# Gated cross-attention block on 8 cores: order of the peaks and of W1's subtraction, and the order at the start of the expert stage

## Chip, cores and metric

One Trainium2 chip, 8 cores, one program on all of them; no core talks to another. Each core takes 4 of the 32 sequences. The metric is the time on the device of the slowest core, in microseconds (us).

## What is computed

```python
x = x + tanh(g_xattn) * xattn(layernorm(x), ctx, ctx, mask)   # 16 heads of 8, S = D = 128
x = x + tanh(g_ffn) * ffn(layernorm(x))

# xattn: q, k, v projections with bias; scores / sqrt(8); masked; softmax; values; @ Wo.T + bo
# ffn:
h = x @ Wm + bm                       # each token -> 8 pieces ("ffn heads") of 16
t = h.reshape(-1, 16)
w = softmax(t @ expert_emb)           # 16 experts
topw, topi = top_k(w, 2)
hmid = gelu(einsum('td,edi->tei', t, W1) + b1)
eo = einsum('tei,eio->teo', hmid, W2) + b2
comb = (eo at topi * topw).sum()      # then reshape and @ Wo + bo
```

## The kernel before

It is written by hand for five engines, each with its own queue in program order; semaphores order them among each other. A core's 4 sequences (0 to 3) go in two halves of two sequences (half 0, half 1), 256 tokens each.

**First stage, attention.** For each half, k and q are projected on TensorE (`k_proj`, `q_proj`, L911 and L931) and copied out by ScalarE: `keys_high` (k in bf16, L803), `keys` (k in f32, L806), `quads` (q in bf16, four pieces of 32 rows, L809), `queries` (q in f32, L818). VectorE's `keys_apart` (L466 to L471) writes four masked copies of bf16 k into `k_diag`; `queries_apart` (L473 on VectorE, L821 on ScalarE) does so with f32 q into `q_diag`. The softmax's shift is a row maximum of a cheap bf16 score: for sequence b and quad i of heads, `peak_mask(b, i)` (L949) puts the mask bias into one of two PSUM banks, taking turns, and `peak_product(b, i)` (L959) adds the bf16 scores; VectorE's `peak(b, i)` (L446) reduces the bank to 4 maxima. A mask of the next but one peak waits for that reduction. After four peaks `max_turn(b)` (L979) transposes the maxima, and VectorE's `shift(b)` (L454) spreads them. The exact scores go into four other banks: `score_masks(b, h)` (L987), `scores(b)` (L1001, f32), `shifted(b)` (L1011, subtracts the shift). ScalarE's `exps(b, h)` (L788) takes the exponent of two banks at a time. `values_sum(b)` and `weights_sum(b)` (L1032, L1044) multiply by v and by ones; VectorE's `denominator(b)` and `attended(b)` (L492, L497) divide. `attn_out(g)` (L1047) projects half g, `residual(g)` (L502) adds it to x, `ln2_stats(g)`, GpSimd's `rstd` and `ln2(g)` normalise, `x2_turn(g)`, `h_proj(g)` and `logits(g)` lead to the router. Both halves' q, k and v, the peaks of sequences 0 and 1, and the copies are interleaved by hand in every engine's queue (L660 to L685 on VectorE, L833 to L861 on ScalarE, L1205 to L1245 on TensorE).

**W1 in three bf16 parts.** ScalarE writes `w1_off` (L848), GpSimd adds it to `w1_raw` into `w1_left` (128x1024 f32, L313), ScalarE writes `w1_off` again (L856), and GpSimd makes `w1_stk` (L333). GpSimd's queue ahead of that holds `values(0)`, the scaled bias `tbo` and `values(1)` (L296 to L311); behind it `pickb`, a memset of `h_stk`, two `residual_bias` and others (L314 to L338).

**Second stage, experts.** 32 units, n = 0 to 31. `first_product(n)` (L1127) writes two PSUM banks, ScalarE takes Gelu of them (L893, 32 times), and `second_product(k)` (L1147) multiplies the two units 2k and 2k + 1 by W2 into one of two `y_bank`s. It may write output k only when output k - 2 has been taken out of its bank, by ScalarE (`SCALAR_OUTPUTS`, L61 and L897) or by VectorE (`biased(k)`, L619). The fourth output is k = 3. The loop at L1303 issues in turn `first_product(n)`, what `behind(n)` names (L1284: the second half's `attn_out(1)`, `x2_turn(1)`, `h_proj(1)`, `logits(1)`, the gates' transposes and their spreading, `repeat_gates(k)`), and at odd n `second_product`. While the experts run, VectorE does the routing of both halves (`peak_logit`, `logits_shift`, `best_ranks`, `top_rank`, `gate_root`, `chosen`, `leave_out`, `second_ties` and others, L703 to L747) and multiplies outputs by gates (`gated_held(k)`, L624). GpSimd splits the gates and h of half 1 into bf16 parts (`share_parts`, with `h_parts(1)`, L384), adds the second layer's bias to x (`residual_bias`, L323, queued at L414) and adds pairs of gated outputs (`add_sides`, L367, queued at L423).

Of the kernel before, what the change touches and what calls it, by code (L numbers as in the profile page):

```python
# [24 lines left out]
HALVES = 2  # L25
# [5 lines left out]
IN_QUAD = HEADS // QUADS  # L31
# [5 lines left out]
FH = 8  # L37
# [8 lines left out]
UNITS = FH * SIDES  # L46
# [32 lines left out]
def build(nc, x0, pack_a, pack_b, pack_c, pack_d, pack_e, mask_q, mask_k, w1, out):  # L79
    with ExitStack() as stack:  # L80
# [195 lines left out]
        def _(pool):  # L276
# [19 lines left out]
            def values(g):  # L296

                pool.wait_ge(v_raw_ready, g + 1)
                if g == 0:
                    pool.wait_ge(xn_ready, 2)  # L300
                    pool.wait_ge(v_zero, 1)
                    pool.wait_ge(d_in, 16)
                blk = v_blk[:, g * SEQ:(g + 1) * SEQ, :, :]
                dst = bass.AP(blk.tensor, blk.offset, [list(blk.ap[0]), [4 * 32, SEQ * QUADS], [32 + DK, 4], [1, DK]])
                nc.gpsimd.tensor_tensor(dst, v_raw[:, g, :].rearrange("p (c j d) -> p c j d", j=4, d=DK),
                                        at["bv"].rearrange("p (c j d) -> p c j d", j=4, d=DK), ALU.add).then_inc(v_sb, 1)
# [2 lines left out]
            pool.wait_ge(tanh_ready, 2)  # L309
            nc.gpsimd.tensor_scalar(tbo[:, :], at["bo"], tgx[:, 0:1], None, ALU.mult).then_inc(tb_ready, 1)  # L310
            values(1)  # L311
            pool.wait_ge(w1_off_ready, 1)
            nc.gpsimd.tensor_tensor(w1_left[:, :], w1_raw[:, :], w1_off[:, :], ALU.add).then_inc(w1_left_ready, 1)  # L313
            pool.wait_ge(e_in, 16)  # L314
# [8 lines left out]
            def residual_bias(g, dst, src, bias, ready, done):  # L323

                pool.wait_ge(ready, g + 1)
                nc.gpsimd.tensor_tensor(dst.rearrange("p (b d) -> p b d", b=SEQ), src.rearrange("p (b d) -> p b d", b=SEQ),
                                        bias[:, :].unsqueeze(1).broadcast_to([P, SEQ, D]), ALU.add).then_inc(done, 1)
# [39 lines left out]
            def add_sides(g, pair):  # L367

                last = g * FH + 2 * pair + 1
                if last < HELD:  # L370
                    pool.wait_ge(rep_read, last + 1)
                else:
                    pool.wait_ge(*y_done(last))
                f = slice(2 * pair, 2 * pair + 2)
                nc.gpsimd.tensor_tensor(z[:, g, 0, f, :], z[:, g, 0, f, :], z[:, g, 1, f, :], ALU.add).then_inc(z_sum, 1)  # L375
# [35 lines left out]
            rstd(1, ve2, rs2, ln2_ve, ln2_rs)  # L411
            gate_shares(0)
            share_parts(0)
            for g in range(HALVES):  # L414
                pool.wait_ge(tb_ready, 2)
                residual_bias(g, x2[:, g, :], x2[:, g, :], tbf, x2n_ready, x2b_ready)
            second_ranks(1)
            powers(1)
            both(1)
            kept(1)  # L420
            gate_shares(1)
            share_parts(1)
            for g in range(HALVES):  # L423
                for pair in range(FH // 2 - g):
                    add_sides(g, pair)

        @block.vector
        def _(dve):
# [228 lines left out]
            def norm1(g):  # L657
                normalise(g, x_of[g], mv1, rs1, ln1_rs, xn, xn_ready)
# [8 lines left out]
            stats(1, x_of[1], bn1, mv1, ve1, ln1_bn, ln1_mv, ln1_ve)  # L667
            mask_bias(mask_ki, mask_kb, mk_in, mk_ready)
            peak(0, 0)
            norm1(1)  # L670
            peak(0, 1)
            peak(0, 2)
            queries_apart(0, (0, 1, 2))
            keys_apart(1, (0, 1))
            peak(0, 3)
            keys_apart(1, (2, 3))
            shift(0)
            peak(1, 0)
            peak(1, 1)
            peak(1, 2)  # L680
            peak(1, 3)
            peak(2, 0)
            shift(1)
            peak(2, 1)
            denominator(0)  # L685
            attended(0)
# [25 lines left out]
            attended(3)  # L712
            leave_out(0)
            peak_logit(0, 2)
            residual(1)
            ln2_stats(1)
            second_ties(0)
            second_ranks(0)
            ln2(1)
            top_rank(0, 2)  # L720
# [6 lines left out]
            logits_shift(1)  # L727
            best_ranks(1)
            top_rank(1, 1)
            gate_root(1)  # L730
            chosen(1, 1)
            leave_out(1)
            peak_logit(1, 2)
            biased(3)
            gates_copy(0)
            second_ties(1)
            gate_over(1)
# [34 lines left out]
        def _(act):  # L772
# [61 lines left out]
            keys(0)  # L834
            x_copy(0)
            v_copy(0)
            quads(0, (0,))
            queries(0)
            quads(0, (1,))
            keys(1)  # L840
            quads(0, (2,))
            keys_high(1)
            v_copy(1)
            quads(0, (3,))
            queries_apart(0, (3,))
            x_copy(1)
            act.wait_ge(w1_in, 16)
            nc.scalar.activation(w1_off[:, :], w1_raw[:, :], ACT.Copy, scale=col(C_W1A)).then_inc(w1_off_ready, 1)  # L848
            quads(1, (0, 1))
            queries(1)  # L850
            quads(1, (2,))
            exps(0, 0)
            exps(0, 1)
            quads(1, (3,))
            act.wait_ge(w1_left_ready, 1)
            nc.scalar.activation(w1_off[:, :], w1_left[:, :], ACT.Copy, scale=col(C_W1B)).then_inc(w1_off_ready, 1)  # L856
            queries_apart(1, (0, 1, 2, 3))
            exps(1, 0)
            exps(1, 1)
            exps(2, 0)  # L860
            exps(2, 1)  # L861
            act.wait_ge(x2T_ps, 1)
# [41 lines left out]
        def _(pe):  # L904
# [307 lines left out]
            k_proj(1)  # L1212
            peak_mask(0, 1)
            peak_product(0, 0)
            v_proj(1)
            peak_product(0, 1)
            peak_mask(0, 2)
            peak_product(0, 2)
            x_turn(1)
            score_masks(0, 0)  # L1220
            peak_mask(0, 3)
            peak_mask(1, 0)
            peak_product(0, 3)
            q_proj(1)
            peak_product(1, 0)
            score_masks(0, 1)
            peak_mask(1, 1)
            max_turn(0)
            scores(0)
            peak_product(1, 1)  # L1230
            shifted(0)
            peak_mask(1, 2)
            peak_product(1, 2)
            peak_mask(1, 3)
            peak_product(1, 3)
            score_masks(1, 0)
            peak_mask(2, 0)
            score_masks(1, 1)
            peak_product(2, 0)
            max_turn(1)  # L1240
            scores(1)
            peak_mask(2, 1)
            shifted(1)
            peak_product(2, 1)
# [34 lines left out]
            first_stacks()  # L1279
            values_sum(3)  # L1280
            first_product(0)
            weights_sum(3)

            def behind(n):  # L1284

                if n == 2:
                    attn_out(1)
                if n == 6:
                    x2_turn(1)
                if n == 7:  # L1290
                    h_proj(1)
                if n == 8:
                    logits(1)
                if n in GATES_AT:
                    gates_turn(GATES_AT.index(n))
                for k in REP_AT.get(n, ()):
                    repeat_gates(k)
                if n == 2 * UNITS:
                    sum_experts(0, (0,))
                if n == 2 * UNITS + 1:  # L1300
                    sum_experts(0, (1,))

            for n in range(HALVES * UNITS + Y_LAG):  # L1303
                if 0 < n < HALVES * UNITS:
                    first_product(n)
                behind(n)
                if n > Y_LAG and n % 2 == 1:
                    second_product((n - Y_LAG) // 2)
            sum_experts(1, (0, 1))
            project_first()  # L1310
            project_last()
# [92 lines left out]
```

## Time and profile before

| | us |
|---|---|
| median of 3 runs | 94.9 |
| lowest, highest | 94.66, 97.07 |
| the profiled execution | 94.73 |
| its span, first to last instruction, slowest core | 93.2 |
| its other cores' spans | 92.1 to 93.2 |

The trace is of the profiled execution, and the times in its rows run from the start of the span. What lies around the span is 94.73 - 93.2 = 1.53 us. PE is TensorE's matmul queue, PEld its weight loads, DVE is VectorE, ACT is ScalarE, POOL is GpSimd. A timeline row is: start, length, engine, line and operation, what is written and read, how many merged into the row, and in brackets how long the engine was idle ahead of it and who ended that. The granted TensorE clock of this core is 1.00 of full speed over the whole span.

### The profile page before, as it was taken

The numbers are of one execution on the slowest core, as the hardware profiler recorded it, in microseconds if no ns is written. First come the engines' busy times: TensorE is split into PE (matmuls) and PEld (weight loads), VectorE is DVE, ScalarE is ACT, GpSimd is POOL, SyncE is SP. The second block draws the span as 40 slices with busy tenths as digits, with TensorE's granted clock in tenths as the row PEclk, the third lists the DMA queues.
The fourth block names the chain that finished last, engine by engine and source line by source line (L and its number), as shares of the span: only waits on it lengthen the run. The fifth ranks groups of instructions, "written<-read, shape, count | busy, mean of one in ns | idle before, by whom it ended". The sixth has DMA issues, their size and how long they took to land.

```text
span 93.2 us, 2296 instructions; the slowest of 8 cores (92.1 to 93.2 us)
## 1 busy us (share of the span) xinstructions
PE 81.4 (87%) x701; PEld 35.4 (38%) x710; DVE 64.8 (70%) x137; ACT 61.1 (66%) x88; POOL 39.6 (42%) x54
## 2 busy tenths in 40 slices
PE   3995989479999999988969989959999999998980
PEld 1334433123566344535632223233333433332470
DVE  1039599985547789357988838999995875387840
ACT  3334799359940061157978999995999979976110
POOL 6930366983960003000000248843377899351300
PEclk9999999999999999999999999999999999999999
DMA  0979991000000000005310003260000000000003
GB/s 0 266 157 294 313 335 53 0 4 18 0 0 0 7 0 0 7 0 169 95 32 0 7 0 107 69 156 13 0 7 0 0 0 4 0 0 7 0 13 99
DMA packets 4801, 5.20 MB, mean 56 GB/s; under 512 B 326, under 2 KB 4022, under 8 KB 4662
## 3 DMA queue, kind: packets, MB, share of 16 engines
q1 hardware_dynamic: 4646, 4.85, 18.4%
q10 hardware_dynamic: 144, 0.21, 0.6%
q8 instruction: 6, 0.10, 0.4%
q14 instruction: 5, 0.04, 0.2%
HBM read 3.98 MB, written 1.05 MB: 54 GB/s over the span
## 4 chain that ended last, share of the span: by engine, by line
PE 63%; DVE 12%; issue 10%; DMA 6%; ACT 4%; SPq 1%; DVEq 1%; ACTq 0%
PE psum L1160 13%; PE psum L1143 10%; PE psum L1027 9%; PE psum L946 7%; DMA mask_qi<-mask_q 6%; PE psum L1107 4%; PE psum L1008 3%; PE psum L967 3%; PE psum L1176 2%; ACT hid L893 2%; PE psum L1018 2%; DVE k_diag L470 1%; PE psum L1050 1%; PE psum L1066 1%; DVE m_sb L452 1%
## 5 line engine op out<-in xcount | busy, mean ns | idle before, releaser
L893 ACT ACTIVATE hid<-psum 128x1024 f32<-128x1024 f32 x32 | 31.3, 1026 | 3.8 <-PE psum L1143 3.8
L1160 PE MATMUL psum<-hid,sb_e 128*32 128x512 f32 x128 | 17.0, 604 | 1.0 <-DVE prob L622 1.0
L1143 PE MATMUL psum<-h_stk,w_stk 128*128 128x512 bf16 x59 | 17.3, 381 | 0.7 <-issue 0.4
L289 POOL TENSOR_TENSOR rs<-ve,minus_half 128x2 f32<-128x2 f32 x4 | 3.0, 741 | 27.6 <-DVE ve L437 27.6
L794 ACT ACTIVATE prob<-psum 128x1024 f32<-128x1024 f32 x8 | 7.8, 1022 | 9.1 <-PE psum L1018 9.1
L452 DVE TENSOR_REDUCE m_sb<-psum 128x4 f32<-128x512 f32 x16 | 10.4, 683 | 3.4 <-PE psum L967 3.1
L375 POOL TENSOR_TENSOR w_rep<-w_rep 128x512 f32<-128x512 f32 x7 | 8.8, 1274 | 4.8 <-DVE w_rep L628 2.5
L1143 PEld LDWEIGHTS psum<-h_stk,w_stk 128*128 128x128 bf16 x64 | 4.6, 97 | 14.1 <-issue 13.5
L495 DVE RECIPROCAL rden<-psum 128x128 f32<-128x128 f32 x4 | 3.8, 958 | 3.5 <-PE psum L1027 3.5
L946 PE MATMUL psum<-mask_qb,identb 128*128 128x512 bf16 x16 | 5.9, 381 | 0.4 <-DVE m_sb L452 0.3
L628 DVE TENSOR_TENSOR w_rep<-psum,prob 128x512 f32<-128x512 f32 x8 | 5.2, 676 | 1.2 <-PE psum L1107 1.2
L1107 PE MATMUL psum<-gT,repb 128*128 128x256 bf16 x32 | 5.5, 272 | 0.3 <-DVE w_rep L634 0.3
L946 PE MATMUL psum<-mask_kb,identb 128*128 128x512 bf16 x16 | 4.7, 378 | 0.6 <-issue 0.3
L967 PE MATMUL psum<-k_diag,q_quads 128*128 128x512 bf16 x13 | 4.9, 379 | 0.2 <-issue 0.2
L909 PE MATMUL psum<-warm 128*128 128x512 bf16 x8 | 3.6, 628 | 1.6 <-DVE warm L655 1.6
L1160 PEld LDWEIGHTS psum<-hid,sb_e 128*32 128x32 f32 x128 | 2.6, 108 | 6.1 <-issue 5.8
L1008 PE MATMUL psum<-q_diag,k_full 32*128 32x512 f32 x32 | 4.6, 640 | 0.0
L628 DVE TENSOR_TENSOR w_rep<-psum,v_blk 128x512 f32<-128x512 f32 x4 | 2.7, 688 | 2.6 <-PE psum L1107 2.6
L1107 PEld LDWEIGHTS psum<-gT,repb 128*128 128x128 bf16 x32 | 3.1, 97 | 3.5 <-issue 1.0
L1027 PE MATMUL psum<-prob,v_blk 128*32 128x128 f32 x128 | 4.3, 276 | 0.0
L1027 PE MATMUL psum<-prob,sb_d 128*32 128x128 f32 x128 | 4.3, 275 | 0.0
L815 ACT ACTIVATE q_quads<-psum,sb_a 32x256 bf16<-32x256 f32 x8 | 3.7, 466 | 0.7 <-PE psum L933 0.5
(144 smaller groups left out, 143.9 us busy)
## 6 DMA issues: line engine op xcount, KB each, us to landing
sb_e<-pack_e SPq DMA_DIRECT2D x1, 1032.0 KB, 11.1
w_raw<-w SPq DMA_DIRECT2D x1, 512.0 KB, 8.6
sb_d<-pack_d SPq DMA_DIRECT2D x1, 384.0 KB, 7.9
h_scr<-h_part SPq DMA_DIRECT2D x2, 192.0 KB, 2.3
h_stk<-h_scr SPq DMA_DIRECT2D x1, 384.0 KB, 3.9
h_stk<-h_scr SPq DMA_DIRECT2D x1, 288.0 KB, 3.2
mask_qi<-mask_q SPq DMA_DIRECT2D x1, 256.0 KB, 5.3
sb_c<-pack_c SPq DMA_DIRECT2D x1, 256.0 KB, 6.2
```

Of the source, the lines that this page charges most:

```text
L375: nc.gpsimd.tensor_tensor(z[:, g, 0, f, :], z[:, g, 0, f, :], z[:, g, 1, f, :], ALU.add).then_inc(z_sum, 1)
L452: nc.vector.reduce_max(m_sb[:, b, i, 0:IN_QUAD], peak_bank[k % 2].rearrange("p (j n) -> p j n", n=S), AXX).then_inc(m_ready, 1)
L628: nc.vector.tensor_tensor(gate_rows(z, k).rearrange("p f n -> p (f n)"), rep_bank(k)[:, :], held(k), ALU.mult).then_inc(rep_read, 1)
L794: nc.scalar.activation(prob[:, b % PROB_BUFS, 2 * h:2 * h + 2, :].rearrange("p i n -> p (i n)"), psum[:, 2 * h:2 * h + 2, :].rearrange("p ...
L893: nc.scalar.activation(hid[:, n % HID_BUFS, :], psum[:, slot:slot + 2, :].rearrange("p k n -> p (k n)"), ACT.Gelu).then_inc(hid_sb, 1)
L946: mm(dst[:, :], identb[:, :], mask_tile[:, b, :].unsqueeze(1).broadcast_to([P, IN_QUAD, S]), start=True, stop=False, skip_group_check=True)
L967: mm(peak_bank[k % 2], q_quads[:, g, i, first:first + S], k_diag[:, b, :, :].rearrange("p j n -> p (j n)"), start=False, stop=True, skip_g ...
L1008: mm(score_bank[i], k_full[rows, g, first:first + S], q_diag[rows, b, :, :].rearrange("p j n -> p (j n)"), start=False, stop=False, skip_g ...
L1027: last = mm(dst[c * 32:(c + 1) * 32, :], factor(c, j), prob[:, b % PROB_BUFS, c, j * S:(j + 1) * S], start=(j == 0), stop=(j == IN_QUAD - 1))
L1107: last = mm(rep_bank(k)[:, odd * N:(odd + 1) * N], repb[:, first:first + P], gT[:, g, pair, :], start=True, stop=True)
L1143: last = mm(bank[2 * (n % 2) + k], w1_stk[:, tile * P:(tile + 1) * P], h_stk[:, g, pair, :].rearrange("p f n -> p (f n)"), start=True, sto ...
L1160: last = mm(y_bank[k % 2][t * 32:(t + 1) * 32, :], at["w2"][:, tile * 32:(tile + 1) * 32], hid[:, slot, t % 2 * 2 * N:(t % 2 + 1) * 2 * N] ...
```

## The change

Orders and waits are changed, and no operation is added, removed or resized.

1. GpSimd: `values(0)` loses its wait for `xn_ready`, `values(1)` gets one for `shift(0)`, and the subtraction into `w1_left` one for all four copies of half 1's k. The two `residual_bias` of the second layer move from behind `share_parts(0)` to behind `add_sides(1, 0)`.
2. VectorE: the four peaks of sequence 0 stand in a row, then `queries_apart`, then `norm1(1)`, then `shift(0)`. Half 1's `keys_apart` goes between and behind the peaks of sequence 1. `shift(1)` goes ahead of `peak(2, 0)`. `second_ties(0)` goes ahead of `residual(1)`, and `biased(3)` ahead of `gate_root(1)`.
3. ScalarE: the four pieces of `quads` stand together in each half; half 1's `quads` and `queries` go behind `exps(0, 1)`; `exps(1, h)` go ahead of W1's second part and half 1's `queries_apart`; `x_copy(1)` goes behind W1's first part.
4. TensorE: the peaks are reordered to match, `x_turn(1)` and `q_proj(1)` come later, and `scores(1)` ahead of `max_turn(1)`.
5. TensorE: `first_product(1)` goes ahead of `weights_sum(3)`, and `attn_out(1)` goes from ahead of `first_product(3)` to behind `second_product(0)`.

```diff
 def values(g):                                  # GpSimd
     pool.wait_ge(v_raw_ready, g + 1)
     if g == 0:
-        pool.wait_ge(xn_ready, 2)
         pool.wait_ge(v_zero, 1)
         pool.wait_ge(d_in, 16)
+    else:
+        pool.wait_ge(shifts_ready, 1)
...
 values(1)
+pool.wait_ge(diag_ready[1], IN_QUAD)
 pool.wait_ge(w1_off_ready, 1)
 nc.gpsimd.tensor_tensor(w1_left[:, :], w1_raw[:, :], w1_off[:, :], ALU.add).then_inc(w1_left_ready, 1)
...
 share_parts(0)
-for g in range(HALVES):
-    pool.wait_ge(tb_ready, 2)
-    residual_bias(g, x2[:, g, :], x2[:, g, :], tbf, x2n_ready, x2b_ready)
...
 share_parts(1)
+for pair in range(FH // 2):
+    add_sides(0, pair)
+add_sides(1, 0)
+pool.wait_ge(tb_ready, 2)
 for g in range(HALVES):
-    for pair in range(FH // 2 - g):
-        add_sides(g, pair)
+    residual_bias(g, x2[:, g, :], x2[:, g, :], tbf, x2n_ready, x2b_ready)
+for pair in range(1, FH // 2 - 1):
+    add_sides(1, pair)
...
 peak(0, 0)                                      # VectorE
-norm1(1)
 peak(0, 1)
 peak(0, 2)
+peak(0, 3)
 queries_apart(0, (0, 1, 2))
-keys_apart(1, (0, 1))
-peak(0, 3)
-keys_apart(1, (2, 3))
+norm1(1)
 shift(0)
 peak(1, 0)
 peak(1, 1)
+keys_apart(1, (0,))
 peak(1, 2)
+keys_apart(1, (1,))
 peak(1, 3)
+keys_apart(1, (2, 3))
+shift(1)
 peak(2, 0)
-shift(1)
...
 peak_logit(0, 2)
+second_ties(0)
 residual(1)
 ln2_stats(1)
-second_ties(0)
...
 top_rank(1, 1)
+biased(3)
 gate_root(1)
 chosen(1, 1)
 leave_out(1)
 peak_logit(1, 2)
-biased(3)
...
-quads(0, (0,))                                  # ScalarE
+quads(0, (0, 1, 2, 3))
 queries(0)
-quads(0, (1,))
+queries_apart(0, (3,))
 keys(1)
-quads(0, (2,))
 keys_high(1)
 v_copy(1)
-quads(0, (3,))
-queries_apart(0, (3,))
-x_copy(1)
 w1_off, first part
-quads(1, (0, 1))
-queries(1)
-quads(1, (2,))
+x_copy(1)
 exps(0, 0)
 exps(0, 1)
-quads(1, (3,))
+quads(1, (0, 1, 2, 3))
+queries(1)
+exps(1, 0)
+exps(1, 1)
 w1_off, second part
 queries_apart(1, (0, 1, 2, 3))
-exps(1, 0)
-exps(1, 1)
...
 peak_product(0, 0)                              # TensorE
+peak_product(0, 1)
 v_proj(1)
-peak_product(0, 1)
 peak_mask(0, 2)
 peak_product(0, 2)
+peak_mask(0, 3)
+peak_product(0, 3)
+peak_mask(1, 0)
+peak_product(1, 0)
+max_turn(0)
+peak_mask(1, 1)
+peak_product(1, 1)
+score_masks(0, 0)
+score_masks(0, 1)
+scores(0)
 x_turn(1)
-score_masks(0, 0)
-peak_mask(0, 3)
-peak_mask(1, 0)
-peak_product(0, 3)
-q_proj(1)
-peak_product(1, 0)
-score_masks(0, 1)
-peak_mask(1, 1)
-max_turn(0)
-scores(0)
-peak_product(1, 1)
 shifted(0)
 peak_mask(1, 2)
 peak_product(1, 2)
+q_proj(1)
 peak_mask(1, 3)
 peak_product(1, 3)
 score_masks(1, 0)
 peak_mask(2, 0)
 score_masks(1, 1)
+scores(1)
+max_turn(1)
 peak_product(2, 0)
-max_turn(1)
-scores(1)
 peak_mask(2, 1)
 shifted(1)
...
 first_product(0)
+first_product(1)
 weights_sum(3)
...
-    if n == 2:
-        attn_out(1)
...
 for n in range(HALVES * UNITS + Y_LAG):
-    if 0 < n < HALVES * UNITS:
+    if 1 < n < HALVES * UNITS:
         first_product(n)
     behind(n)
     if n > Y_LAG and n % 2 == 1:
         second_product((n - Y_LAG) // 2)
+    if n == 3:
+        attn_out(1)
```

## Rows read from the trace of the kernel before

**Rows 1.** The page: its head

```profile
span 93.2 us, 2296 instructions; the slowest of 8 cores (92.1 to 93.2 us)
```

**Rows 2.** The chain that ended last, in order of time: start, us, what

```profile
15.71 0.74 DVE k_diag L470
```

**Rows 3.** The view of tile k_diag's line: duration min/median/max in ns, start, forms

```profile
L470 DVE TENSOR_SCALAR k_diag<-k_bf,sb_a x8: 274/281/2007, 7.6 to 17.6; 128x256 bf16<-128x256 bf16 x8
```

**Rows 4.** Timeline of VectorE, 11 to 24 us

```profile
11.02 0.69 DVE L452 TENSOR_REDUCE m_sb<-psum 128x4 f32<-128x512 f32 x1 [0.92 <-PE psum L967]
...
12.14 1.28 DVE L452 TENSOR_REDUCE m_sb<-psum 128x4 f32<-128x512 f32 x2
13.34 1.38 DVE L477 TENSOR_SCALAR q_diag<-q_full,sb_a 128x256 f32<-128x256 f32 x3
...
15.64 2.61 DVE L470 TENSOR_SCALAR k_diag<-k_bf,sb_a 128x256 bf16<-128x256 bf16 x2
18.17 0.68 DVE L457 TENSOR_TENSOR shifts<-psum,sb_a 128x512 bf16<-128x512 f32 x1
...
23.20 0.68 DVE L457 TENSOR_TENSOR shifts<-psum,sb_a 128x512 bf16<-128x512 f32 x1
```

**Rows 5.** Timeline of GpSimd, W1's second and third part

```profile
15.44 2.13 POOL L313 TENSOR_TENSOR w_left<-w_raw,w_off 128x1024 f32<-128x1024 f32 x1 [0.86 <-ACT w_off L848]
...
23.34 2.13 POOL L333 TENSOR_TENSOR w_stk<-w_left,w_off 128x1024 bf16<-128x1024 f32 x1 [1.57 <-ACT w_off L856]
```

**Rows 6.** Timeline of TensorE, 11 to 26 us

```profile
11.86 0.38 PE L946 MATMUL psum<-mask_qb,identb 128*128 128x512 bf16 x1 [0.15 <-DVE m_sb L452]
...
16.32 1.14 PE L1008 MATMUL psum<-q_diag,k_full 32*128 32x512 f32 x8
19.11 0.40 PE L1018 MATMUL psum<-shifts,ones 32*128 32x512 bf16 x4 [1.64 <-DVE shifts L457]
...
24.02 0.40 PE L1018 MATMUL psum<-shifts,ones 32*128 32x512 bf16 x4
```

**Rows 7.** Timeline of ScalarE, 19 to 27 us

```profile
19.59 1.94 ACT L794 ACTIVATE prob<-psum 128x1024 f32<-128x1024 f32 x2 [2.43 <-PE psum L1018]
...
23.10 1.69 ACT L825 ACTIVATE q_diag<-q_full,sb_a 128x256 f32<-128x256 f32 x4
```

**Rows 8.** Busy time by stretch: stretch, us, PE, PEld, DVE, ACT, POOL

```profile
24.00:46.00 22.00, 20.90 (x313) 11.62 (x320) 14.66 (x32) 9.81 (x15) 3.84 (x6) 1.00 0.07 22
```

**Rows 9.** Timeline of TensorE, 45 to 68 us

```profile
45.10 0.59 PE L1143 MATMUL psum<-h_stk,w_stk 128*128 128x512 bf16 x2
...
48.41 0.68 PE L1050 MATMUL psum<-sb_d,attnT 128*128 128x128 f32 x4 [0.73 <-DVE attnT L500]
...
62.78 1.07 PE L1160 MATMUL psum<-hid,sb_e 128*32 128x512 f32 x8 [1.00 <-DVE prob L622]
...
67.28 0.38 PE L1107 MATMUL psum<-gT,repb 128*128 128x256 bf16 x2
```

**Rows 10.** Timeline of ScalarE, 45 to 70 us

```profile
47.34 1.94 ACT L893 ACTIVATE hid<-psum 128x1024 f32<-128x1024 f32 x2 [0.53 <-PE psum L1143]
...
53.61 0.39 ACT L881 COPY xT<-psum 128x256 f32<-128x256 f32 x1
...
64.54 1.94 ACT L893 ACTIVATE hid<-psum 128x1024 f32<-128x1024 f32 x2 [1.10 <-PE psum L1143]
```

**Rows 11.** Timeline of VectorE, 51 to 61 us

```profile
51.93 0.60 DVE L442 TENSOR_SCALAR xn<-x,mv,rs 128x128 f32<-128x128 f32 x2
...
59.98 0.95 DVE L559 TENSOR_TENSOR hot<-tie,top 128x256 f32<-128x256 f32 x1
```

**Rows 12.** The views of two lines of VectorE: duration min/median/max in ns

```profile
L559 DVE TENSOR_TENSOR hot<-tie,top x4: 424/472/949, 45.9 to 66.9; 128x256 f32<-128x256 f32 x4
...
L536 DVE SCALAR_TENSOR_TENSOR tie<-lg_sh,sb_e x2: 409/640/872, 44.9 to 58.0; 128x256 f32<-128x256 f32 x2
```

**Rows 13.** Timeline of GpSimd, 59 to 62 us

```profile
59.87 1.65 POOL L326 TENSOR_TENSOR x<-x,tbf 128x256 f32<-128x256 f32 x2
```

## The prediction

> **What bounds the kernel now.** I read the page's head first (span 93.2 us [rows 1]; the execution took 94.73, so 1.53 lie around it), then the chain that ended last, then the engines' timelines where the chain leaves TensorE. TensorE carries most of the chain; the change works at the places where it stands still.
>
> Place one is 15 to 19 us. The chain runs there through VectorE's `k_diag` [rows 2]. Eight such copies have a median of 281 ns and a longest of 2007 [rows 3]; the last two take 2.61 together [rows 4]. They start at 15.64, and at 15.44 GpSimd began a 2.13 us subtraction over 128x1024 f32 [rows 5]: the slow copy ends with it. Behind the copies waits `shift(0)` (18.17 [rows 4]), TensorE stands 1.64 before `shifted(0)` at 19.11 [rows 6], and ScalarE 2.43 before `exps(0)` at 19.59 [rows 7]. The reader is to see that one DVE copy holds three engines. The chain's piece at 15.71 begins as `peak(0,3)` gives its result; that peak is so late because `norm1(1)`, three `q_diag` (1.38 [rows 4]) and two `k_diag` stand between the peaks.
>
> From 24 to 46 TensorE is busy 20.90 of 22.00 us [rows 8]: it neither makes up nor loses much, so what comes earlier at 24 comes earlier at 45. Place two is the start of the experts: Gelu waits 0.53 for `first_product(1)` before 47.34 [rows 10], and TensorE 0.73 before `attn_out(1)` at 48.41 [rows 9]. Place three: `second_product(5)` waits 1.00 for VectorE's `biased(3)` until 62.78 [rows 9], and Gelu 1.10 before 64.54 [rows 10].
>
> **The first stage, step by step.** A handover costs 0.15 (the bracket at 11.86 [rows 6]). Two 512-column bf16 matmuls take 0.59 and one 0.38 [rows 9, 6], so the pitch is 0.21. Two reductions take 1.28 and one 0.69 [rows 4]: pitch 0.6.
>
> Peaks of sequence 0: the first starts at 11.02 as before, the second behind it at 11.62. The third must wait for the first's end (11.71), a handover, a mask (0.21), a product (0.38) and a handover: 12.60; the fourth starts at 13.20 and ends at 13.89, before at 15.71 [rows 2]. That is 1.8 us. ScalarE now writes q's four pieces in a row; at one in 0.5 they are ahead of the peaks, and a slower piece would cost what it takes over 0.6.
>
> VectorE then has three `q_diag` (1.38 at most, the first of them was slowed), two `xn` (0.60 [rows 11]) and `shift(0)` (0.68): over at 16.5 at the latest, before at 18.85. TensorE in that time: `max_turn(0)` from 14.05, the second peak's pair of sequence 1 and four score masks, six at 0.21, to 15.4; `scores(0)` 1.1 [rows 6] to 16.5; `x_turn(1)` 0.2. So `shifted(0)` starts at 16.7 and TensorE sets it, 2.4 earlier. ScalarE's copy of x (0.39 [rows 10], the same copy in half 1) fills the time of `shifted`, and `exps(0)` starts at 17.4, 2.2 earlier. W1's first part is over by then.
>
> What is late next: `exps(0)` 1.94 [rows 7] to 19.35, handover, two masks 0.4: 19.9; `scores(1)` 1.1: 21.0; `max_turn(1)`, now behind them, 0.3, handover, `shift(1)` 0.68, handover: `shifted(1)` at 22.3 against 24.02 [rows 6]. I take **1.75 us** for the first stage. In this sum TensorE stands 0.7 before `shifted(1)`: the new order of `scores(1)` and `max_turn(1)` takes back part of the 2.4. The bounds: 2.2 if `shifted(1)` keeps the gain of `exps(0)`; 1.2 if each of some five handovers costs 0.1 more.
>
> The other moves cost nothing here. Half 1's k copies fall between peaks that wait for TensorE (two masks, two products and `q_proj(1)`), at 0.28 each. `w1_left` now starts at about 20.1, behind the last of them, and ends at 22.2; W1's second part stands on ScalarE behind `exps(1)` at 24.6, so 2.4 us cover it, and half 1's four `q_diag` (1.69 [rows 7]) are ready at 27.5, with `scores(2)` due at 29.4 (31.2 less 1.75). GpSimd's rest of the queue ends some 3 us later than before and is due only at 34 (second normalisation). SyncE's copy of ones into `h_stk` moves from 20.2 to about 25, due at 43. The new wait of `values(1)` on `shift(0)` (16.5) holds `w1_left` behind it in GpSimd's queue, which waits longer for k's copies anyway; `values(0)` without its wait runs beside reductions.
>
> Which VectorE work must be kept clear of GpSimd? The rows show `k_diag` (SBUF to SBUF bf16) held by a factor 7, `hot` (two SBUF inputs) at 949 ns beside a `residual_bias` against 424 [rows 12, 13], and `tie` at 872 against 409. The Trainium skill, GPSIMD Engine Reference, Specifications, says the two engines share SBUF interfaces and names VectorE's 2-port modes and instructions with two SBUF inputs as those that contend. By that rule the reductions and `shift(1)`, which read PSUM, keep their times beside the moved `values(0)` and `w1_left`, and the first stage's 1.75 stands; the nearest rows agree for `shift`: 0.68 alone at 18.17, 0.68 again at 23.20 with GpSimd at work from 23.34 [rows 4, 5]. By the same rule GpSimd's splitting of gates would meet `gate_root` at its new place, which is rival two.
>
> **The expert stage**, in the old clock (the 1.75 left out). `first_product(1)` now ends 1.0 us sooner, so Gelu 1 follows Gelu 0 directly: ScalarE gains 0.53 [rows 10]. `weights_sum(3)`, and with it the last attention output, comes 0.43 later. `first_product(3)` goes at 47.8, to 48.2; `second_product(0)` 1.0 to 49.2; `attn_out(1)` 0.68 to 49.9, before 49.09 [rows 9]. The second half's chain is thus 0.8 late: `residual(1)`, statistics, GpSimd's rstd, `xn` from 52.7 to 53.3 instead of 51.93 to 52.53 [rows 11], `x2_turn(1)` with a handover of 0.2 and 0.42 to 53.95, ScalarE's copy at 54.05 instead of 53.61 [rows 10]. There ScalarE, 0.7 ahead, stands in its queue: the 0.53 is lost and **0.4 more**. If the handovers are shorter, 0.25.
>
> The fourth output. VectorE's routing chain starts with `logits(1)`, 0.4 late. With `residual_bias` (1.65 [rows 13]) moved, `hot` falls from 0.95 to 0.42: -0.53; `tie` meets another GpSimd instruction, between -0.3 and 0 (I take -0.3: GpSimd's run too is 0.8 late). `biased(3)` ends near 60.1, `second_product(5)` goes when TensorE arrives: 61.78 + 0.3 = 62.1 against 62.78. Gelu 14 follows Gelu 13 without its 1.10 of idling, at 63.75: 0.8 sooner, net of the 0.4. The next handover that VectorE sets is the fourth gate bank (`repeat_gates(3)`, 67.28 [rows 9]): the routing's -0.4 and a spare 0.1 put it at 66.75, which keeps **0.6** of it. Behind it ScalarE is dense again. `residual_bias` falls near 79 to 81, between two `add_sides` that wait for outputs anyway, due at the end (89). For this stage I take -0.6, between -0.8 and +0.4.
>
> Sum: 94.73 - 1.75 - 0.6 = 92.4 for the profiled execution; the median was 94.9, 0.17 above it. I predict **92.5 us**.
>
> **Rivals.** One, the forecast: both gains, 91.9 to 93.0.
> Two, the expert stage gives nothing: the routing stays bound by contention. GpSimd's splitting runs to 60.7; if `tie` is held by two of its instructions in a row or `gate_root` and `hot` both, each costs 0.5 [rows 12], VectorE's chain returns to the old clock, and the late `attn_out(1)` eats the rest. 94.73 - 1.75 + 0 gives 93.0, 93.1 on the median. For it: the late x2 chain puts all of it 0.8 later. Against: the widest collision, 1.65, is gone.
> Three, the first stage's gain is halved: the peaks are held by TensorE's queue, where a mask stands behind `v_proj(1)` or `q_proj(1)`, 0.2 to 0.4 each at two or three places, or ScalarE's later quads. Then the first stage gives 0.9, and the experts, halved too, 0.3: 94.9 - 1.2 = 93.7. Against: TensorE has idle time there now.
> Four, slower: ScalarE blocks at W1's second part. If `w1_left` ends later than 24.6 instead of 22.2, `q_diag` of half 1 moves with it, and from 2 us more `scores(2)` and all behind it move too. To come out slower than before it must also eat 2.35, that is end beyond 29: a subtraction held to over 8 us against 2.13. That would give 95.5. Nothing in the rows speaks for it but the sharing of the ports, from which GpSimd itself might suffer.
> Five, more than forecast: `shifted(1)` keeps 2.2 and the late x2 chain hides: 91.4 to 91.9.
> That the change doesn't do what it says is excluded: the subtraction waits by semaphore for the copies.
>
> **How the numbers follow.** Forecast 0.50, two 0.22, three 0.14, four 0.04, five 0.10. Faster by over 2% means below 93.0, and 2% is about what a measurement of this kernel can tell from no change: the forecast nearly all (0.47), five, and a fifth of two (0.05): 0.62. Slower 0.04. Within: 0.34. The range, 91.6 to 93.8, leaves out half of five, four, and the tails of two and three.
>
> **What would show it.** Right: no `k_diag` over 0.4 us; `exps(0)` at 17.2 to 17.7; `shifted(1)` at 22.1 to 22.6 with some 0.7 of idling before it; `values_sum(0)` 1.75 earlier; `attn_out(1)` behind the first `second_product`, ScalarE idle before the half 1 copy of x2; no idling of TensorE before `second_product(5)`; `hot` of half 1 at 0.42. Wrong: a DVE operation over twice its usual length in 13 to 24 or 57 to 62 us, TensorE waiting in 24 to 46 for half 1's `q_diag`, or an idle ScalarE at the spreading of the gates.

## The result

The changed kernel's median is 93.64 us (93.35 to 94.09, 4 runs), and its time is **0.987 of the time before [0.982, 0.992]**: 1.3% faster, where 92.5 us and more than 2% had been forecast. The profiled execution took 93.58 us against 94.73. The same file, run again beside the experiments, gave 0.988 [0.984, 0.992].

The page's head, kernel after:

```profile
span 92.0 us, 2296 instructions; the slowest of 8 cores (91.4 to 92.0 us)
```

The span is 1.2 us shorter than in [rows 1]. The start of a span moves a few tenths with the arrival of the inputs (the first peak's reduction starts at 10.46 to 11.15 us over all the profiles here), so I measure every kernel from two of its own events: the start of that reduction (P), and the start of the first Gelu (G). The end is the start of TensorE's last row, the output projection of half 1. Each number is a difference of starts in the timelines, in us. The profiled execution of e2_experts, one of the runs below, was slower, with its slowest core at a granted clock of 0.98; its numbers are those of core 1, at 1.00. G and the end in the kernel before, and G in after:

```profile
45.79 1.02 ACT L893 ACTIVATE hid<-psum 128x1024 f32<-128x1024 f32 x1
...
89.90 0.61 PE L1202 MATMUL psum<-sb_e,attnT 128*128 128x128 f32 x4
```

```profile
44.26 3.92 ACT L893 ACTIVATE hid<-psum 128x1024 f32<-128x1024 f32 x4
```

| kernel | P to shifted(0) | P to exps(0) | P to shifted(1) | P to G | G to copy of x2, half 1 | G to `best` | G to gates copy `gT` | G to end |
|---|---|---|---|---|---|---|---|---|
| before | 8.09 | 8.57 | 13.00 | 34.77 | 7.82 | 11.11 | 16.77 | 44.11 |
| after | 6.28 | 6.77 | 11.72 | 33.50 | 8.61 | 12.24 | 16.92 | 44.24 |
| difference | -1.81 | -1.80 | -1.28 | -1.27 | +0.79 | +1.13 | +0.15 | +0.13 |

`best` is the first reduction of half 1's routing, `gT` the first copy of spread gates on VectorE. So the first stage gave 1.27, and the expert stage nothing: it lost 0.13. How each came about stands in the timelines of after. First VectorE in the first stage:

```profile
12.29 1.29 DVE L456 TENSOR_REDUCE m_sb<-psum 128x4 f32<-128x512 f32 x2 [0.25 <-PE psum L967]
...
14.80 0.69 DVE L461 TENSOR_TENSOR shifts<-psum,sb_a 128x512 bf16<-128x512 f32 x1
...
19.55 0.47 DVE L474 TENSOR_SCALAR k_diag<-k_bf,sb_a 128x256 bf16<-128x256 bf16 x2
...
21.64 0.69 DVE L461 TENSOR_TENSOR shifts<-psum,sb_a 128x512 bf16<-128x512 f32 x1 [1.62 <-PE psum L985]
```

The fourth peak ends at 13.58, the slow pair of `k_diag` [rows 4] is a 0.47 pair, and the first shift starts at 14.80 instead of 18.17. The second shift, though, now follows 1.62 us of idling that ends with `max_turn(1)` (L985). GpSimd's subtraction starts as the copies end:

```profile
15.63 0.73 POOL L306 TENSOR_TENSOR v_blk<-hT,sb_d 128x256 f32<-128x256 f32 x1 [3.65 <-DVE shifts L461]
20.23 2.12 POOL L315 TENSOR_TENSOR w_left<-w_raw,w_off 128x1024 f32<-128x1024 f32 x1 [3.87 <-DVE k_diag L474]
```

TensorE in the same stretch:

```profile
13.84 0.30 PE L985 MATMUL psum<-sb_b,m_sb 128*128 128x128 f32 x1
...
15.60 1.14 PE L1008 MATMUL psum<-q_diag,k_full 32*128 32x512 f32 x8
16.67 0.44 PE L921 MATMUL psum<-sb_b,xn 128*128 128x128 f32 x2
17.04 0.40 PE L1018 MATMUL psum<-shifts,ones 32*128 32x512 bf16 x4
...
20.14 1.14 PE L1008 MATMUL psum<-q_diag,k_full 32*128 32x512 f32 x8
21.21 0.33 PE L985 MATMUL psum<-sb_b,m_sb 128*128 128x128 f32 x1
22.48 0.40 PE L1018 MATMUL psum<-shifts,ones 32*128 32x512 bf16 x4 [0.51 <-DVE shifts L461]
```

And the places of the expert stage where TensorE had waited [rows 9], with the one where it waits now:

```profile
47.86 0.71 PE L1050 MATMUL psum<-sb_d,attnT 128*128 128x128 f32 x4
...
52.37 0.41 PE L921 MATMUL psum<-sb_b,xn 128*128 128x128 f32 x2 [1.38 <-DVE xn L446]
...
60.95 1.06 PE L1160 MATMUL psum<-hid,sb_e 128*32 128x512 f32 x8
...
65.80 0.38 PE L1107 MATMUL psum<-gT,repb 128*128 128x256 bf16 x2 [0.20 <-DVE w_rep L632]
```

Neither the 0.73 ahead of `attn_out(1)` nor the 1.00 ahead of the fourth output is left. In their place TensorE stands 1.38 us before `x2_turn(1)` (52.37), a wait that the kernel before does not have: the late `attn_out(1)` has made half 1's `xn` late. The fourth output stands 60.95 - 44.26 = 16.69 behind G, against 62.78 - 45.79 = 16.99 before; the last row, the fourth gate bank, 21.54, against 67.28 - 45.79 = 21.49 before [rows 9]. The gain of 0.30 at 61 is gone by 66. The chain of waits says where half 1's routing lost time (columns as in [rows 2]):

```profile
56.07 0.02 DVEq L528
56.09 0.41 issue
56.50 0.44 DVE best L529
...
56.99 0.04 issue
57.03 0.44 DVE lg_sh L534
...
57.56 0.94 DVE tie L540
```

Two things there: `tie` is held by a factor two, as before, and between the semaphore at 56.07 and `best` at 56.50 lie 0.41 us in which nothing is waited for. At the next operation of the same chain, `logits_shift`, the same step takes 0.04 (56.99 to 57.03).

### The profile page after: what moved, and what is told of

Read it like the earlier page. It is cut to its first block, busy times and chain, and to the rows that moved or that the text cites. A ratio compares the mean times of both kernels' runs of the same rounds, so it can differ in the third digit from the quotient of the medians.

```text
span 92.0 us, 2296 instructions; the slowest of 8 cores (91.4 to 92.0 us)
## 1 busy us (share of the span) xinstructions
PE 82.6 (90%) x710; PEld 35.5 (39%) x710; DVE 61.5 (67%) x137; ACT 60.9 (66%) x88; POOL 39.2 (43%) x54
## 4 chain that ended last, share of the span: by engine, by line
PE 61%; DVE 13%; issue 10%; ACT 5%; DMA 4%; POOL 2%; DVEq 1%; ACTq 0%; POOLq 0%
PE psum L1160 12%; PE psum L946 9%; PE psum L1143 8%; PE psum L1027 6%; PE psum L1008 5%; DMA x_sb<-x 4%; PE psum L967 4%; PE psum L1107 3%; PE psum L1176 2%; PE psum L921 2%; POOL rs L289 2%; ACT hid L893 2%; PE psum L1066 1%; PE psum L1050 1%; ACT L875 1%
## 5 line engine op out<-in xcount | busy, mean ns | idle before, releaser
L1143 PE MATMUL psum<-h_stk,w_stk 128*128 128x512 bf16 x64 | 18.4, 381 | 0.2 <-ACT hid L893 0.2
L967 PE MATMUL psum<-k_diag,q_quads 128*128 128x512 bf16 x16 | 5.9, 380 | 0.0
L461 DVE TENSOR_TENSOR shifts<-psum,sb_a 128x512 bf16<-128x512 f32 x4 | 2.8, 690 | 2.4 <-PE psum L985 2.4
```

The costliest lines, as they stand in the source:

```text
L967: mm(peak_bank[k % 2], q_quads[:, g, i, first:first + S], k_diag[:, b, :, :].rearrange("p j n -> p (j n)"), start=False, stop=True, skip_g ...
L1143: last = mm(bank[2 * (n % 2) + k], w1_stk[:, tile * P:(tile + 1) * P], h_stk[:, g, pair, :].rearrange("p f n -> p (f n)"), start=True, sto ...
```

## The experiments

**Which half of the change works.** The changed kernel with all edits of the expert stage taken back, and the kernel before with those edits alone.

```diff
 # e1_first_stage: after, with these taken back
-            first_product(1)            # ahead of weights_sum(3)
-            second_ties(0)              # ahead of residual(1)
-            biased(3)                   # ahead of gate_root(1)
 # attn_out(1) again ahead of first_product(3), residual_bias again behind share_parts(0)
 # e2_experts: before, with the same edits made
```

> The changed kernel with all its edits of the expert stage taken back (order at its start, the fourth output, the place of the second residual_bias and of second_ties); the first stage's edits stay. Theory L (the later attn_out(1) delays the second half's chain by 0.8 us and eats what the other expert edits give): the first stage's 1.5 us is the whole gain, so the ratio to before is 0.983 to 0.987, the same as the changed kernel's, with first_product(0) at 43.6 and the half 1 copy of x at 52.1. Rival F (the first stage gains less on the clock than the profile shows, and the expert edits carry part of it): 0.990 or above.

> The kernel before with the expert stage's edits alone. Theory L: nothing, ratio 0.998 to 1.003; Gelu idle before the half 1 copy of x by about 1.2 us, no idling before second_product(5). Rival F: 0.993 or below. The forecast's own term would give 0.6 us, 0.994.

Measured: 0.988 [0.985, 0.991] for the first stage alone (93.51 us beside 94.72 for before), 1.000 [0.997, 1.003] for the experts alone (94.57). The whole change is the first stage. P to G is 33.50 in the one and 34.79 in the other, so the parts don't act on each other there.

**The two orders that the ledger points at.** `attn_out(1)` earlier, and `max_turn(1)` ahead of `scores(1)` as it was.

```diff
 # e3_early_attn, TensorE's loop, n == 3: ahead of second_product(0)
+                if n == 3:
+                    attn_out(1)
...
                     second_product(n // 2)
-                if n == 3:
-                    attn_out(1)
 # e4_turn_first
-            scores(1)
             max_turn(1)
+            scores(1)
```

> The changed kernel with one move: attn_out(1) stands ahead of second_product(0), behind first_product(3). Theory L: attn_out(1) goes at 47.3 instead of 47.9, the half 1 copy of x and logits(1) come 0.5 us sooner, and so does the end: 0.4 to 0.6 us below the changed kernel, ratio 0.979 to 0.982. Rival C (VectorE's routing, held by GpSimd's splitting of gates at tie, sets the end whatever the second half's chain does): logits(1) sooner, the end within 0.1 us of the changed kernel, 0.986.

> The changed kernel with max_turn(1) ahead of scores(1) again. If the order of these two takes back part of the first stage's gain, shift(1) runs beside scores(1), shifted(1) starts at 21.6 to 21.8 instead of 22.48 and everything behind is 0.7 us sooner: ratio 0.978 to 0.981. Rival: exps(1) or the products of sequence 2, which wait for ScalarE's later quads of half 1, hold the line, and under 0.3 us comes through: 0.984 or above.

Measured: e3 0.985 [0.982, 0.988], 93.25 us; e4 0.983 [0.980, 0.985], 93.14 us; beside them before took 94.72. Both come short in the ratio. But e4's own profile gives what was expected: P to shifted(1) falls from 11.72 to 11.10 and P to G from 33.50 to 32.87, 0.63 us. TensorE in e4:

```profile
20.40 0.27 PE L985 MATMUL psum<-sb_b,m_sb 128*128 128x128 f32 x1
20.60 1.14 PE L1008 MATMUL psum<-q_diag,k_full 32*128 32x512 f32 x8
22.21 0.40 PE L1018 MATMUL psum<-shifts,ones 32*128 32x512 bf16 x4
```

No idling is left ahead of `shifted(1)`: `shift(1)` now runs beside `scores(1)`.

In e3 the copy of x2 comes only 0.30 sooner (8.31 behind G) and not the 0.5 expected, because its input is itself late. TensorE and VectorE in e3:

```profile
47.70 0.68 PE L1050 MATMUL psum<-sb_d,attnT 128*128 128x128 f32 x4 [0.38 <-DVE attnT L504]
```

```profile
48.51 0.42 DVE L547 TENSOR_TENSOR tie<-lg,best 128x256 f32<-128x256 f32 x1
48.85 0.48 DVE L509 SCALAR_TENSOR_TENSOR x<-psum,tgx,x 128x256 f32<-128x256 f32 x1
```

`attn_out(1)` waits for `attnT` (`weights_sum(3)` is now behind `first_product(1)`), and `residual(1)` stands behind `second_ties(0)` on VectorE, its operation at 48.51 here.

**All of the old start of the experts.** The fourth output and `residual_bias` stay moved; the rest goes back.

```diff
 # e7_old_start: after, with
-            first_product(1)            # ahead of weights_sum(3)
-            second_ties(0)              # ahead of residual(1)
+                if n == 2:
+                    attn_out(1)         # ahead of first_product(3)
```

> The changed kernel with the order at the start of the expert stage taken back (first_product(1) behind weights_sum(3), attn_out(1) ahead of first_product(3), second_ties(0) behind the statistics); biased(3) and residual_bias stay at their new places. Theory L: from Gelu 0 to the half 1 copy of x 7.8 us instead of 8.6, and the end comes 0.6 to 0.8 us sooner than the changed kernel's: ratio 0.978 to 0.981. Rival C (VectorE's routing under contention sets the end): under 0.2 us sooner, 0.985.

Measured: 0.976 [0.972, 0.979], 92.45 us. G to the copy of x2 is 7.82 again and G to end 43.15 against 44.24: these three moves together cost 1.1 us, 0.79 of it at the copy of x2.

**What W1's wait is worth alone.** One line on the kernel before:

```diff
 # e5_wait_only, GpSimd
             values(1)
+            pool.wait_ge(diag_ready[1], IN_QUAD)
             pool.wait_ge(w1_off_ready, 1)
```

> The kernel before with one line added: GpSimd's subtraction into w1_left waits for all four copies of half 1's k. No order is changed. Theory P (the collision of that subtraction with one k_diag is nearly all of the first stage's gain): k_diag at 0.28 each, shifted(0) sets out right behind scores(0), near 17.4 instead of 19.1, and 1.0 to 1.5 us reach the end, ratio 0.985 to 0.990. Rival O (the order of the peaks is what gains; the collision alone moves TensorE's wait to the late peaks): under 0.5 us, 0.995 or above.

Measured: 0.972 [0.969, 0.976], 92.09 us beside 94.57: one line beats the whole change by 1.5 us. P to G is 33.52, the same as after: **the reordering of peaks, copies and scores added nothing by the first Gelu.** It makes `exps(0)` 0.55 sooner (6.77 against 7.32), and `shifted(1)` is level again (11.72 against 11.75), which is about the 0.63 of e4. The subtraction and the copies in e5:

```profile
15.39 0.47 DVE L471 TENSOR_SCALAR k_diag<-k_bf,sb_a 128x256 bf16<-128x256 bf16 x2
16.25 0.69 DVE L458 TENSOR_TENSOR shifts<-psum,sb_a 128x512 bf16<-128x512 f32 x1 [0.40 <-PE psum L986]
```

```profile
16.06 2.12 POOL L314 TENSOR_TENSOR w_left<-w_raw,w_off 128x1024 f32<-128x1024 f32 x1 [1.74 <-DVE k_diag L471]
```

No theory of mine had the rest: e5 touches no line of the expert stage, and G to end falls from 44.11 to 43.04. VectorE in e5, where before had `tie` 0.87 and `hot` 0.95:

```profile
55.27 0.42 DVE L526 TENSOR_REDUCE best<-psum 128x16 f32<-128x256 f32 x1 [0.20 <-PE psum L1075]
...
56.34 0.42 DVE L537 SCALAR_TENSOR_TENSOR tie<-lg_sh,sb_e 128x256 f32<-128x256 f32 x1
...
57.36 0.29 DVE L573 TENSOR_SCALAR ex<-th 128x256 f32<-128x256 f32 x1
57.57 0.62 DVE L560 TENSOR_TENSOR hot<-tie,top 128x256 f32<-128x256 f32 x1
...
59.83 0.69 DVE L618 COPY gT<-psum 128x1024 bf16<-128x1024 bf16 x1
```

GpSimd in e5:

```profile
54.10 0.40 POOL L389 CAST parts<-share 128x256 bf16<-128x256 f32 x1 [0.45 <-POOL share L383]
...
56.44 0.86 POOL L393 TENSOR_TENSOR share_left<-share,parts 128x256 f32<-128x256 f32 x1
```

GpSimd's splitting starts 0.45 after its own predecessor, 0.3 later than before. So `tie` starts 0.10 ahead of `share_left`, not 0.09 behind it as before, and now GpSimd is the one held (0.86 instead of 0.68). The idea that came of it: the extra `wait_ge` shifts a stall that is bound to the place in an engine's list of instructions. VectorE's list is longer by one in the changed kernel, since `keys_apart(1, ...)` is called three times instead of twice, and there `best` has the 0.41.

**Is it the count of instructions?** First on VectorE, then on GpSimd. Each removes a wait that is redundant.

```diff
 # e6_one_wait_fewer: after, in keys_apart
-                dve.wait_ge(k_high, g + 1)
+                if heads != (1,):
+                    dve.wait_ge(k_high, g + 1)
 # e8_wait_same_count: e5_wait_only, ahead of the first layer's residual_bias
-            pool.wait_ge(tb_ready, 1)
```

> The changed kernel without one redundant wait of VectorE: keys_apart(1, (1,)) no longer waits for the bf16 k that keys_apart(1, (0,)) has waited for. In the changed kernel's trace VectorE's first reduction of half 1's logits starts 0.43 us after its wait is over, 0.04 in the kernel before, which has one VectorE instruction less ahead of it. Theory I (a stall of the instruction stream, bound to the count of instructions ahead, falls there onto the chain): with one less it falls behind the reduction, under its 0.42 us; best starts 0.36 sooner and the end comes 0.2 to 0.4 us sooner than the changed kernel's. Rival: the delay belongs to the data or the PSUM bank, nothing moves, equal within 0.1 us in the profile.

> The kernel before with the wait of e5 added, and one redundant wait of GpSimd taken out later (the second one for the scaled bias), so that GpSimd's instructions from there on are counted as before. Theory I (a stall of GpSimd's instruction stream, at a fixed count, put its splitting of gates 0.36 us later in e5 and out of VectorE's way): the stall is hidden again, tie, ex and hot are held as in the kernel before, first gates copy 16.8 us behind Gelu 0 instead of 15.7, and the gain shrinks to the first stage's 1.25 us: ratio 0.984 to 0.989. Rival: the expert stage's 1.1 us in e5 come from the wait itself (work done in another order before 27 us), and the ratio stays at 0.972.

Measured: e6 0.986 [0.982, 0.990]; e8 0.984 [0.979, 0.989], 93.27 us. In both the stall is gone from its place. VectorE in e6:

```profile
55.84 0.42 DVE L530 TENSOR_REDUCE best<-psum 128x16 f32<-128x256 f32 x1 [0.20 <-PE psum L1075]
...
58.87 0.90 DVE L564 TENSOR_TENSOR hot<-tie,top 128x256 f32<-128x256 f32 x1
```

`best` starts 11.88 behind G instead of 12.24. The end gains only 0.15 of it, since `hot` now meets a GpSimd instruction (0.90 against 0.42). GpSimd and VectorE in e8:

```profile
54.01 0.40 POOL L388 CAST parts<-share 128x256 bf16<-128x256 f32 x1
```

```profile
56.55 0.87 DVE L536 SCALAR_TENSOR_TENSOR tie<-lg_sh,sb_e 128x256 f32<-128x256 f32 x1
...
57.86 0.78 DVE L572 TENSOR_SCALAR ex<-th 128x256 f32<-128x256 f32 x1
58.57 0.95 DVE L559 TENSOR_TENSOR hot<-tie,top 128x256 f32<-128x256 f32 x1
```

With the count of before, the order of before comes back: no stall ahead of the splitting, `tie` 0.87, `hot` 0.95, and G to end 44.10. One redundant wait is worth 1.06 us behind G (43.04 against 44.10), all but 0.01 of e5's surprise. P to G differs too, 33.39 in e8 against 33.52; why, no run shows. Nor does any show what stalls the engine.

**The two moves of the routing, alone on the kernel before.**

```diff
 # e9_fourth_only, VectorE
+            biased(3)
             gate_root(1)
 # e10_bias_only, GpSimd: behind add_sides(1, 0)
+            for g in range(HALVES):
+                pool.wait_ge(tb_ready, 2)
+                residual_bias(g, ...)
```

> The kernel before with biased(3) moved ahead of gate_root(1) and nothing else. Theory R (the end follows VectorE's first gates copy by 27.3 us in every run so far; the copy stands behind biased(3) in either order): the 1.00 us wait of TensorE before second_product(5) goes, the gates copy stays at 16.8 us behind Gelu 0, and the end doesn't move: within 0.1 us by the profile, ratio 0.998 to 1.002. Rival, the forecast's step (the wait of TensorE and the 1.10 of ScalarE are on the path): 0.4 us or more sooner.

> The kernel before with the second residual_bias moved to where the change has it, nothing else. Theory R with contention: hot of half 1 falls from 0.95 to 0.42, the gates copy comes 0.5 us sooner, and so does the end: ratio 0.993 to 0.996. Rival: ex and tie remain held and the next hold moves onto hot, no gain, 0.998 or above.

Measured: e9 0.997 [0.994, 1.000], G to end 44.08: 0.03 us. The fourth output is 1.07 sooner behind G and its wait of 1.00 gone (it starts at 61.44, G is at 45.52); others stand in its place, at the gate banks, 1.8 and 5.5 us later. TensorE in e9:

```profile
61.44 1.06 PE L1160 MATMUL psum<-hid,sb_e 128*32 128x512 f32 x8
...
63.23 0.60 PE L1107 MATMUL psum<-gT,repb 128*128 128x256 bf16 x4 [0.19 <-DVE gT L617]
...
66.92 0.38 PE L1107 MATMUL psum<-gT,repb 128*128 128x256 bf16 x2 [0.45 <-DVE w_rep L628]
```

e10: 0.995 [0.991, 1.000]; by its profile `hot` runs 0.41, `gT` comes 0.55 sooner behind G and so does the end (43.56).

Alone the two moves give 0.03 and 0.55; together they give more. e1 and e7 differ in just these two, and G to end is 44.30 in the one and 43.15 in the other, 1.15 sooner. `gate_root`'s operation `ex` shows why: 0.79 in before, 0.81 in e9, 0.78 in e10, 0.28 in after and e7. Before and after, VectorE, with GpSimd's last split of half 0 (`parts`) in after:

```profile
59.28 0.79 DVE L572 TENSOR_SCALAR ex<-th 128x256 f32<-128x256 f32 x1
```

```profile
58.90 0.68 POOL L398 TENSOR_TENSOR parts<-share_left,parts 128x256 bf16<-128x256 f32 x1
```

```profile
59.59 0.28 DVE L576 TENSOR_SCALAR ex<-th 128x256 f32<-128x256 f32 x1
```

With `biased(3)` ahead of it, `ex` starts as that split ends (59.58) and is not held. In e9 it starts as late, at 59.66, but there a `residual_bias` follows the split on GpSimd at 59.59 and holds it.

**The parts that pay, together.** e7 (old start of the experts), e4 (`max_turn(1)` first), e6 and, on GpSimd, the wait that e8 removes.

> The changed kernel with what the runs point to: the order at the start of the expert stage taken back (e7), max_turn(1) ahead of scores(1) (e4), and one redundant wait less on VectorE and one on GpSimd, so that neither's instruction stall falls on the routing. From peak 0 to Gelu 0 32.9 us, from there to the first gates copy 15.5 to 15.9, to the end 42.8 to 43.2: 1.7 to 2.0 us below the changed kernel, ratio 0.967 to 0.971. If theory I is wrong or the holds return, from Gelu 0 44 us and 0.980.

Measured: **0.966 [0.962, 0.971]**, 91.56 us beside 94.65: the fastest here, 3.4% ahead of before and some 2 us of the changed kernel. P to G 32.86, G to end 43.03. Whether the wait taken out on GpSimd helps in it no run shows: `tie` runs 0.86 here and 0.69 in e7, which keeps that wait. VectorE in e11:

```profile
57.99 0.42 DVE L563 TENSOR_TENSOR hot<-tie,top 128x256 f32<-128x256 f32 x1
```

**The ledger of all runs**, in the columns of the result but for `shifted(0)`:

| kernel | P to exps(0) | P to shifted(1) | P to G | G to copy of x2 | G to `best` | G to `gT` | G to end |
|---|---|---|---|---|---|---|---|
| e1 | 6.78 | 11.73 | 33.50 | 7.81 | 11.47 | 16.96 | 44.30 |
| e2 | 8.58 | 13.02 | 34.79 | 8.61 | 11.88 | 16.53 | 43.88 |
| e3 | 6.77 | 11.72 | 33.50 | 8.31 | 11.95 | 16.63 | 43.93 |
| e4 | 6.77 | 11.10 | 32.87 | 8.61 | 12.25 | 16.91 | 44.23 |
| e5 | 7.32 | 11.75 | 33.52 | 7.82 | 11.11 | 15.67 | 43.04 |
| e6 | 6.78 | 11.73 | 33.50 | 8.61 | 11.88 | 16.77 | 44.09 |
| e7 | 6.77 | 11.72 | 33.50 | 7.82 | 11.48 | 15.91 | 43.15 |
| e8 | 7.18 | 11.62 | 33.39 | 7.82 | 11.11 | 16.75 | 44.10 |
| e9 | 8.57 | 13.00 | 34.77 | 7.82 | 11.11 | 16.78 | 44.08 |
| e10 | 8.56 | 13.00 | 34.77 | 7.82 | 11.11 | 16.22 | 43.56 |
| e11 | 6.77 | 11.09 | 32.86 | 7.82 | 11.11 | 15.71 | 43.03 |

The last two columns differ by 27.2 to 27.4 in every row, and before and after too: in these thirteen kernels the end follows the first gates copy, whatever TensorE does ahead of it.

## Why the prediction was wrong

The sum gave 92.4 us for the profiled execution, which took 93.58. Of these 1.2 us, 0.48 lie in the first stage (1.75 forecast, 1.27 measured) and 0.73 in the experts (0.6 gained, 0.13 lost). Both terms ended within the bounds given with them (1.2 to 2.2; -0.8 to +0.4), each on the bad side.

1. **What held the first stage: right.** `k_diag` was held by the subtraction; e5 removes that alone and takes 1.25 us off the first stage.
2. **The first stage, 1.75: mis-sized, it measured 1.27.** The sum put `shifted(0)` at 16.7, that is 5.7 behind P; it came at 6.28. From `max_turn(0)` to `scores(0)` it has 1.35 us and the trace 1.76 (13.84 to 15.60); for `scores(0)` and `x_turn(1)` it has 1.3, and the trace 1.44 (to 17.04). The new order of `scores(1)` and `max_turn(1)` was in the sum, with 0.7 of idling before `shifted(1)`; the trace has 0.51, and e4 puts the order's price at 0.63, which is about what the reordering of the peaks had gained over the wait alone (e5).
3. **The other moves of the first stage at nothing: right.** TensorE was as dense behind it as in [rows 8] (the view of busy time by stretch, with the clock at 1.00 there too):

```profile
22.70:44.70 22.00, 21.29 (x310) 11.49 (x310) 15.13 (x33) 11.88 (x18) 7.94 (x10) 1.00 0.08 23
```

4. **The step that failed most: "the routing's -0.4 and a spare 0.1 put it at 66.75, which keeps 0.6 of it".** The fourth gate bank was forecast at 66.75 in the old clock, 20.96 behind G; it came at 21.54, against 21.49 before. VectorE's routing of half 1 did not come 0.4 sooner: its gates copy came 0.15 later (16.92 against 16.77), as what 6 to 8 cost outweighed what `hot` and `ex` gave. With the routing where it was, TensorE's wait of 1.00 ahead of the fourth output was slack: e9 removes the wait and moves the end by 0.03, and the same VectorE chain holds TensorE again at the gate banks, 1.8 and 5.5 us later.
5. **`residual_bias` off the path of `hot`: right.** 0.53 was forecast, e10 shows 0.55.
6. **The late `attn_out(1)`: right in kind, too small.** I took 0.4 behind the old time of the copy of x2, and 0.79 came. `attn_out(1)` itself is 0.98 later behind G (47.86 - 44.26 = 3.60 against 48.41 - 45.79 = 2.62) where I had 0.8, and from the end of `xn` to `x2_turn(1)` 0.36 pass where I had 0.2. e7 against the changed kernel puts the price of the early `first_product(1)` and what goes with it at 1.1 us, and no forecast term had it gain as much.
7. **`tie`, -0.3: wrong.** It ran 0.93, for it started 0.02 behind `share_left` (57.56 and 57.54).
8. **Not seen at all: the stall of 0.36 ahead of `best`**, from one call of `keys_apart` more.

The expert stage in one sum: +0.79 (copy of x2) and +0.36 (stall), less 0.98 (`best` to `gT`, 5.66 before and 4.68 after: `hot` 0.95 to 0.42, `ex` 0.79 to 0.28, `tie` 0.87 to 0.93), are +0.17 at `gT`, read as +0.15. Rival two, that the expert stage gives nothing, had the outcome with 93.1 and half of the mechanism: contention at `tie` and the late `attn_out(1)`, though the collision at `hot` did go. Rival three had the nearest number, 93.7, by luck: it has the peaks held, and the fourth peak ended 13.58 - 10.76 = 2.82 behind P, where the forecast has 13.89 - 11.02 = 2.87 and before 4.69. The chance of 0.62 for more than 2% rested on steps 2 and 4.

The Trainium skill, GPSIMD Engine Reference, Specifications, names VectorE's 2-port modes and instructions with two SBUF inputs as those that contend with GpSimd. For an operation that reads PSUM the trace of after agrees: `shift(0)` took 0.69 at 14.80, with GpSimd idle until 15.63, and `shift(1)` 0.69 at 21.64, with the subtraction at work until 22.35. The 0.68 at 18.17 that the prediction calls alone was not: in the kernel before, GpSimd ran a cast from 17.51 and a memset from 18.29.

## What to carry to other kernels

A wait in front of a dense engine is worth its length only if the next handover on the same chain moves too: follow the chain to the following two or three handovers, and size how far each of them moves, before booking it. Take a change of order apart before keeping it: here one wait was worth the whole first stage, and three moves of the expert stage cost 1.1 us that the rest could not pay. Two moves that give 0.03 and 0.55 alone can give 1.15 together. Where two engines share a path, a shift of 0.2 us can decide who is held (`tie` in e5), so an edit far ahead, even a redundant wait, can be worth 1 us later; look for a semaphore that is up 0.4 us before its instruction starts.

## What the runs showed of the hardware

**The one that starts second is held until the other ends.** `tie` (two SBUF inputs, 128x256 f32) takes 0.42 alone. Started behind a GpSimd operation with two SBUF inputs, it ends 0.28 after that one does, in the first three of these kernels; started ahead, it keeps its 0.42 and GpSimd's takes 0.86 in place of 0.67.

| kernel | GpSimd's operation, start and end | `tie`, start and end | `tie` took |
|---|---|---|---|
| after | 57.54, 58.21 | 57.56, 58.49 | 0.93 |
| e8 | 56.47, 57.14 | 56.55, 57.42 | 0.87 |
| e6 | 56.62, 57.29 | 56.91, 57.57 | 0.66 |
| e5 | 56.44, 57.30 | 56.34, 56.76 | 0.42 |

The `k_diag` copy of 2.01 us, with one SBUF input, is held likewise by a longer partner: it starts at 15.64, 0.20 behind the subtraction, and ends at 17.64, 0.07 after it [rows 3, 4, 5].

**A stall of about 0.36 us in an engine's own issue**, seen on VectorE (0.41 in place of 0.04) and on GpSimd (0.45 in place of 0.13), that comes and goes with one instruction more or fewer ahead of it. On VectorE it follows the count in every kernel: with the three calls of `keys_apart` and all their waits (after, e1, e3, e4, e7), `best` stands 3.63 to 3.66 behind the copy of x2; in all the others, 3.27 to 3.29. On GpSimd the idling ahead of the splitting is 0.45 to 0.47 where its queue has one wait more than before's (after, e1, e3 to e7) and 0.13 in the others. Its cause stays open.
